# Last stage of a conv/attention/MoE kernel: residual sum loaded in four parts, expert rows gathered up to six tiles ahead

**Profile.** The page is one execution under the profiler, slowest core; times in us unless marked ns, Lnnn a source line. Parts: engine busy times, 40 slices in busy tenths (PEclk is TensorE's granted clock), DMA queues, the critical chain, the costliest instruction groups (busy, mean ns, idle before and its releaser), DMA issues. The chain is left out here.

```text
span 3955.0 us, 47658 instructions
## 1 busy us (share of the span) xinstructions
PE 3480.3 (88%) x16448; PEld 1596.9 (40%) x16449; DVE 1274.3 (32%) x2245; ACT 999.1 (25%) x2002; POOL 421.9 (11%) x433
## 2 busy tenths in 40 slices
PE   6993999799989997999999799996899989989980
PEld 3452777544444442222222254443344434333430
DVE  4544666304040306767677230000000000000104
ACT  2221555312020202555555211110111111111110
POOL 1100111202020100000000013430000000000006
PEclk8996889799999997999999889998999999999995
DMA  4229777502020104223230501105745483677437
GB/s 142 109 99 215 167 163 165 186 6 80 5 74 11 48 11 128 75 78 110 75 112 33 194 0 58 52 23 196 271 175 209 154 308 134 251 264 267 161 114 231
DMA packets 261690, 509.54 MB, mean 129 GB/s; under 512 B 66312, under 2 KB 79416, under 8 KB 261533
## 3 DMA queue, kind: packets, MB, share of 16 engines
q1 hardware_dynamic: 248252, 477.29, 37.2%
q0 software_dynamic: 10240, 26.67, 2.1%
q10 hardware_dynamic: 3040, 3.44, 0.3%
HBM read 390.13 MB, written 127.12 MB: 131 GB/s over the span
## 5 line engine op out<-in xcount | busy, mean ns | idle before, releaser
L945 DVE TENSOR_REDUCE d_raw<-d_psM 128x1 f32<-128x512 f32 x512 | 331.5, 679 | 94.9 <-PE d_psM L744 93.5
L859 ACT ACTIVATE d_p<-d_psS 128x512 f32<-128x512 f32 x512 | 288.9, 597 | 239.6 <-PE d_psS L766 237.0
L2078 DVE TENSOR_TENSOR g_h<-g_silu,g_psU 128x512 f32<-128x512 f32 x92 | 63.2, 687 | 749.9 <-PE g_psU L1919 439.4
L784 PE MATMUL d_psO<-d_p,d_v 128*32 128x512 f32 x1024 | 270.6, 604 | 6.2 <-issue 5.5
L784 PE MATMUL d_psO<-d_p,d_ones 128*32 128x512 f32 x1024 | 269.5, 605 | 0.0
L1366 PE MATMUL c_psM<-c_xnT,c_w 128*128 128x512 f32 x512 | 223.1, 598 | 3.7 <-ACT c_xnT L1200 3.7
L744 PE MATMUL d_psM<-d_kA,d_qA 128*128 128x512 bf16 x512 | 202.4, 396 | 22.1 <-DMA d_v<-v 14.8
L1375 PE MATMUL c_psA<-c_w,c_hT 128*128 128x512 f32 x512 | 220.4, 592 | 0.0
L1919 PE MATMUL g_psG<-g_wg,g_xT 128*128 128x512 f32 x480 | 219.3, 600 | 0.0
L1968 PE MATMUL g_psD<-g_wd,g_hT 128*128 128x512 f32 x480 | 217.4, 595 | 0.0
L1919 PE MATMUL g_psU<-g_wu,g_xT 128*128 128x512 f32 x480 | 215.9, 593 | 0.0
(11 more groups left out here) (251 smaller groups left out, 5351.5 us busy)
## 6 DMA issues: line engine op xcount, KB each, us to landing
g_wg<-L_ffn_wg SPq DMA_DIRECT2D x32, 2048.0 KB, 12.2
g_wu<-L_ffn_wu SPq DMA_DIRECT2D x32, 2048.0 KB, 11.1
g_wd<-L_ffn_wd SPq DMA_DIRECT2D x32, 2048.0 KB, 9.7
xbuf<-d_zeros SPq DMA_DIRECT2D x16, 1280.0 KB, 6.3
g_x<-xbuf SPq DMA_DIRECT2D x33, 512.0 KB, 10.2
out_e<-g_y SPq DMA_DIRECT2D x32, 512.0 KB, 9.9
b_kA<-k SPq DMA_DIRECT2D x64, 220.5 KB
k<-a_pieces SPq DMA_DIRECT2D x8, 1323.0 KB, 4.8
```

The costliest lines, as they stand in the source:

```text
L784: mm = pe.matmul(psO[at * HD:(at + 1) * HD, 0:nq], w, probs[a][buf][0:G.key_rows, j * nq:(j + 1) * nq], start=(f == 0 and j == 0), stop=(l ...
L859: act.activation(probs[a][buf][0:G.key_rows, 0:n], psS[a][buf][0:G.key_rows, 0:n], ACT.Exp).then_inc(exp_done[a], 1)
L945: dve.tensor_reduce(raw[a][:, f:f + 1], psM[i % 2][:], AX.X, ALU.max).then_inc(max_taken, 1)
```

**Timings so far.**

| | us |
|---|---|
| time, median of 3 runs | 3956.78 |
| time, lowest and highest | 3953.8, 3957.98 |
| the profiled execution's own time | 3956.85 |
| its span in the profile | 3955.0 |
| last stage: start of the load of the sum, to the end of the span | 3848.20 to 3955.0 |
| TensorE busy, whole span | 3480.3 (88%) |
| VectorE busy, whole span | 1274.3 (32%) |
| GpSimd busy, whole span | 421.9 (11%) |
| gathers in the last stage: 64 issues on GpSimd, busy | 68.1 |
| issue to landing of a gather, lowest, median, highest | 3.6, 4.6, 7.2 |

**Computes.**

```python
    def _L1_ffn_ref(x, group_centroids, expert_centroids, bias, wg, wu, wd, sg, su, sd):
        ...
        out_e = jnp.einsum('ech,ehd->ecd', h, wd)
        gathered = out_e[flat_e, jnp.minimum(pos, capacity - 1)]
        contrib = gathered * (flat_g * keep.astype(xf.dtype))[:, None]
        routed = jnp.zeros_like(xf).at[tok].add(contrib)
        return (shared + routed).reshape(b, s, d)
    ...
    t = t + _L1_ffn_ref(_ln_t(t), ...)
```

**Modification.** The buffers for gathered rows go from three sets to six. The one load of the sum becomes four of four tiles each, every one with a semaphore of its own, and VectorE waits for a part when it comes to that part's first tile. Gathers, adds and stores keep their number, size and order.

```diff
-    AHEAD = 3
+    AHEAD, GROUP = 6, 4
...
-        acc_in = ctx.enter_context(nc.semaphore("h_acc_in"))
+        acc_in = [ctx.enter_context(nc.semaphore(f"h_acc_in{g}")) for g in range(TILES // GROUP)]
...
-                sp.dma_start(acc[:], scr["acc"].rearrange("(k p) d -> p k d", p=P)).then_inc(acc_in, 16)
+                for g in range(TILES // GROUP):
+                    sp.dma_start(acc[:, g * GROUP:(g + 1) * GROUP, :], scr["acc"][g * GROUP * P:(g + 1) * GROUP * P, :]
+                                 .rearrange("(k p) d -> p k d", p=P)).then_inc(acc_in[g], 16)
...
-                dve.wait_ge(acc_in, 16)
                 for k in range(TILES):
+                    if k % GROUP == 0:
+                        dve.wait_ge(acc_in[k // GROUP], 16)
                     dve.wait_ge(gathered[k % AHEAD], 16 * TOP * (k // AHEAD + 1))
```

**Predicted.** The prediction took GpSimd's 64 gather issues, one after another, to set the end of the last stage. Saving 10.29 - 0.30 - 0.6 = 9.4 us gave 3947.4 us, range 3943.5 to 3951.0.

**Effect.** The kernel takes 3944.77 us (median of 20 runs, 3937.58 to 3952.01), against 3954.49 us for the kernel before (20 runs, 3947.26 to 3959.47).

A forecast was written before the change was run, and what follows sets the result against it.

The forecast's parts named there:

- its one long wait: Last stage, before GpSimd's thirteenth gather: 10.29 us idle until tile 0's adds free buffers; only a normal 0.30 us gap stays.
- either half: Last stage: six sets of buffers, or the first quarter of the sum early, each alone takes the 10.29 us idle time away.
- the gains would not add up: Last stage: both halves remove the same 10.29 us idle time, so together they save it only once.
- One premise: Six sets: GpSimd needs the first set back not before 3878 us, when tile 0 was added even in the old order (3873.7).
- The forecast's 1.23 us for an issue with its gap: Last stage, first twelve gathers, 3848.94 to 3863.70 us: GpSimd takes 1.23 us for each with the gap.
- the term of 0.6 us: Tile 0's adds, now beside GpSimd's issues, lengthen about two of them by 0.32 us each, 0.6 us in all.
- The tail behind the last issue: End of the last stage: the last gather's flight, four adds and a store after GpSimd's last issue keep their length.
- The strongest way to a slower kernel: Last stage: adds beside every issue make all 64 take 1.27 + 0.30 us, 100.5 us in all, giving 3960 us.

**Why the prediction was right, and the term that missed.**

The forecast was 3947.4 us, 9.4 us less than the time of before known then. Measured, it was 3944.77 us, 9.7 us less than the median of before over more runs (3954.49 us); the ratio was 0.9974 with an interval of 0.9967 to 0.9981. Of the 2.6 us between forecast and measured time, 2.3 us are that shift of the starting point, 3956.78 us from three runs.

The main cause is the one forecast: in the last stage GpSimd issues 64 gathers in a row and sets the end, and its one long wait, 10.29 us for buffers until the first tile was added, is gone. After the change no gap between its issues is over 0.31 us, and the last stage fell from 106.80 to 96.80 us.

The forecast that either half, the deeper ring of buffers or the sum in parts, would do it alone, and that the gains would not add up, held too, by the traces; the times of the two halves alone lie too close to tell more. With six sets of buffers and the sum in one load the kernel took 3946.73 us and the stage 97.56; with three sets and the sum in four loads it took 3944.50 us and the stage 96.52. In both the long wait was gone. They remove it from different ends. The four loads make the first adds early: the first tile was done 1.58 us before the issue that needs its buffers back with three sets. The six sets make GpSimd need the buffers late: that issue came 4.8 us after the first tile was done. One premise did not hold with six sets and one load: the first tile was not added as early as in the old order, since its adds began 24.04 us after the load's issue, not 22.40; the 4.8 us covered it.

That issues set the pace, and not the gathers' transfers, was shown by leaving the adds out of the changed kernel: from the start of the first issue to the end of the last it was then 79.84 us where it had been 86.45, with the same transfers. The forecast's 1.23 us for an issue with its gap is slightly short, as it counts eleven gaps for twelve issues; from start to start they were 1.26 us apart. Nothing in the sum hangs on it.

The step that missed was the term of 0.6 us for issues that adds would make longer. Since the first tile's adds now run beside issues and not in idle time, it was to add 0.6 us. Beside those four adds the issues after the change were longer by 0.23 us in all (one of 1.18 us, the others of 0.94 and 0.95), and with three sets and four loads by 0.40. Over the whole stage the issues' busy time even fell, from 68.1 to 67.3 us. The mechanism is there: without any adds the issues were busy for 60.6 us. But its size moves with how adds and issues happen to meet: with the same 64 adds and 64 issues, five kernels had 67.3 to 69.5 us, that is 6.7 to 8.9 us of lengthening. An account of two issues lengthened by 0.32 us each was finer than the rows of one trace could bear.

The tail behind the last issue was to stay; it went from 8.76 to 9.61 us. From the start of the last gather's issue to its landing it took 5.14 us, where it had taken 4.45, and the issue itself was 0.16 us shorter. The other kernels with adds had 8.64 to 9.05 us, those of each half alone among them; what made that one gather slower is not shown. By luck it went against the other miss: from the first issue to the end of the last 10.85 us were saved, and in the stage 10.0.

The strongest way to a slower kernel that was named, all issues as long as those beside an add (1.57 us from one to the next), did not come: the mean after the change was 1.36 us (85.37 us from the first start to the last, 63 steps).

**What to carry to other kernels.**

Where an engine goes through a ring of buffers at a steady pace and stops once, at the ring's first reuse, the stop is the difference of two times: when the first user is done, and when the ring runs out. Making the first user early or the ring long enough both removed it here, and doing both gained hardly more (a last stage of 96.80 us, against 96.52 and 97.56 with one of them). Read the two times from the trace and take the cheaper.

The gain of depth alone was not proportional: with the sum in one load, going from three to four sets of buffers gained 1.4 us of the stage, and from three to six 9.2. With four sets the wait fell only from 10.29 to 7.40 us, as the load landed 2.1 us later beside four more gathers, and longer issues took 1.4 us back. So count on transfers let ahead to compete with a load that everything waits for. Bring the first-needed part of that load early, and the depth that is there may do: the first of four parts landed 5.3 us after its issue, the whole sum in one load after 22.4.

**What the runs showed of the hardware that was not expected.**

The one load of 4 MB landed 22.4 us after its issue beside twelve gathers (three sets of buffers) and 24.5 us after it beside sixteen (four sets); over the first 22 us the DMA engines were busy 0.90 and 0.97 of the time. With six sets, and nineteen gathers issued by then, it was 24.0 us.

A gather's issue on GpSimd takes 0.95 us alone and up to 1.47 us beside VectorE's adds, which last 0.75 us each. Without adds none was over 1.01 us. The Trainium skill, page "SBUF — State Buffer", section "Who interferes with whom", says that a VectorE instruction with two inputs in SBUF contends with a GpSimd instruction that reads SBUF, because its second input comes through a read interface that the two share. The trace agrees as far as it goes: these adds read the gathered rows and the sum from SBUF, the gather reads its indices there, and the lengthening comes and goes with the adds (64 issues busy for 67.3 us with them and 60.6 without, in the changed kernel). Which part of an issue is held up, and so why many take just 0.32 us more (1.27 us), no run here shows; nor does any run separate this from another way in which the adds could hold an issue up.
